# A three-stage perceiver block: half of the first pair's values ahead of its scores, other orders at four seams, identity transposes at the start

**Trace summary.** The page is one execution under the profiler, slowest core; times in us unless marked ns, Lnnn a source line. Parts: engine busy times, 40 slices in busy tenths (PEclk is TensorE's granted clock), DMA queues, the critical chain, the costliest instruction groups (busy, mean ns, idle before and its releaser), DMA issues.

```text
span 1295.7 us, 21249 instructions
## 1 busy us (share of the span) xinstructions
PE 1247.9 (96%) x7718; PEld 1057.9 (82%) x7718; DVE 1020.8 (79%) x1385; ACT 765.4 (59%) x953; POOL 340.3 (26%) x210
## 2 busy tenths in 40 slices
PE   4999999998999999989999999999999999999997
PEld 3799999998788888767888888888888888888885
DVE  5477777777566566656997699999999999999994
ACT  3576666666254454422223677777777777777772
POOL 1254444441113122102411122123222222221112
PEclk9989999999999999999999999999999999999999
DMA  7233333331111111016211799999999999999971
GB/s 241 81 96 100 99 98 98 98 100 31 58 33 57 41 32 41 18 66 259 73 57 57 294 420 413 382 376 359 383 361 372 377 362 368 375 368 386 366 278 20
DMA packets 77093, 262.22 MB, mean 202 GB/s; under 512 B 6848, under 2 KB 40288, under 8 KB 52352
## 3 DMA queue, kind: packets, MB, share of 16 engines
q1 hardware_dynamic: 73472, 253.33, 52.7%
q0 software_dynamic: 3584, 8.39, 2.9%
HBM read 253.04 MB, written 8.65 MB: 202 GB/s over the span
## 4 chain that ended last, share of the span: by engine, by line
PE 51%; issue 2%; DVE 1%; POOL 0%; ACT 0%; POOLq 0%; ACTq 0%; DVEq 0%
PE ps L43 16%; PE ps L45 16%; PE ps L44 16%; PE ps L1601 2%; PE ps L1586 1%; DVE c_slots_lo L1854 1%; POOL c_sgul L1923 0%; DVE c_htl L1849 0%; ACT c_wdh L1722 0%; ACT c_weh L1722 0%; POOLq L1464 0%; POOL c_sdl L1925 0%; DVE c_eo L1864 0%; DVE c_h L1845 0%; ACT all_xth L1687 0%
## 5 line engine op out<-in xcount | busy, mean ns | idle before, releaser
L1854 DVE TENSOR_TENSOR c_slots_lo<-c_slots,c_weh 128x2048 fp32r<-128x2048 f32 x128 | 287.7, 2288 | 9.3 <-ACT c_weh L1722 9.3
L1722 ACT ACTIVATE c_weh<-c_slots 128x2048 fp32r<-128x2048 f32 x128 | 238.1, 1909 | 3.2 <-PE ps L45 2.1
L43 PE MATMUL ps<-c_weh,c_xgtl 128*128 128x512 f32 x512 | 205.1, 401 | 0.0
L1722 ACT ACTIVATE c_wdh<-c_slots 128x2048 fp32r<-128x2048 f32 x64 | 122.8, 1919 | 135.4 <-PE ps L45 135.4
L45 PE MATMUL ps<-c_weh,c_xgth 128*128 128x512 f32 x512 | 200.0, 391 | 0.0
L44 PE MATMUL ps<-c_slots_lo,c_xgth 128*128 128x512 f32 x512 | 199.6, 390 | 0.0
L1854 DVE TENSOR_TENSOR c_slots_lo<-c_slots,c_wdh 128x2048 fp32r<-128x2048 f32 x64 | 146.3, 2286 | 0.0
L1948 POOL TENSOR_TENSOR c_pool_stand<-ident 128x1 f32<-128x1 f32 x16 | 31.8, 1986 | 332.3 <-DVE c_eo L1864 332.3
L45 PEld LDWEIGHTS ps<-c_weh,c_xgth 128*128 128x128 f32 x512 | 96.1, 188 | 20.7
L44 PEld LDWEIGHTS ps<-c_slots_lo,c_xgth 128*128 128x128 f32 x512 | 96.4, 188 | 18.4
L43 PEld LDWEIGHTS ps<-c_weh,c_xgtl 128*128 128x128 f32 x512 | 96.3, 188 | 18.0
(11 more groups left out here) (295 smaller groups left out, 3361.1 us busy)
## 6 DMA issues: line engine op xcount, KB each, us to landing
c_slots<-in_wg SPq DMA_DIRECT2D x64, 1024.0 KB, 7.0
c_slots<-in_wu SPq DMA_DIRECT2D x64, 1024.0 KB, 7.2
c_slots<-in_wd SPq DMA_DIRECT2D x64, 1024.0 KB, 7.0
ctxT_raw<-in_ctxT SPq DMA_DIRECT2D x32, 385.5 KB, 3.3
ctx_raw<-in_ctx SPq DMA_DIRECT2D x32, 384.0 KB, 3.2
x<-in_x SPq DMA_DIRECT2D x8, 256.0 KB, 6.6
b_wqk_raw<-in_attn_wq SPq DMA_DIRECT2D x8, 256.0 KB, 3.0
b_wqk_raw<-in_attn_wk SPq DMA_DIRECT2D x8, 256.0 KB, 3.5
```

Of the source, the lines that this page charges most:

```text
L43: pe.matmul(out, wl, xh, start=start, stop=False)
L1722: act.activation(hi, slots[n][:, a], ACT.Copy).then_inc(we_hi[a], 1)
L1854: dve.tensor_tensor(slots_lo[n][:, a], slots[n][:, a], hi.bitcast(F32), ALU.subtract).then_inc(we_lo[a], 1)
```

**Starting point.**

- median of 3 runs: 1297.25 us
- the profiled execution's own time; its span: 1297.51 us; 1295.7 us
- busy share of the span: TensorE, VectorE, ScalarE, GpSimd: 96%, 79%, 59%, 26%
- TensorE waits over the span, longest: layernormed tokens at the start: 15.5 us in 4 waits, longest 13.0 us
- low part of the turned probabilities, first stage: 5.3 us in 3 waits, longest 2.5 us
- start of the third stage (behind the barrier): 3.3 us in one wait
- TensorE clock granted: 80 to 84 us; 90 to 110 us: 0.50; 1.00
- TensorE clock granted: 345 to 350 us; 576 to 582 us; 582 to 610 us: 0.72; 0.72; 1.00

**Task.**

```
# x: (32, 32, 512) = 1024 tokens; context (32, 257, 384); all float32
x = x + cross_attention(layernorm(x), context, mask)   # 8 heads of 64, W_q, W_k, W_v, W_o, b_o
x = x + self_attention(layernorm(x))                   # 16 heads of 64 over 32 tokens each, rel_bias
h = layernorm(x)
scores = softmax(h @ gate_w.T).T                       # 16 experts
weight, idx = top_k(scores, 128)                       # each expert takes 128 tokens
expert = (gelu(h[idx] @ Wg.T) * (h[idx] @ Wu.T)) @ Wd.T * weight
x = x + scatter_add(expert) + (gelu(h @ Sg.T) * (h @ Su.T)) @ Sd.T
```

**Modification.** Six places are edited. At the start, the identity matrix gets a semaphore of its own, and TensorE transposes it 12 times as soon as it is there, 4 times behind the second turned token group and 6 times behind the fourth; nothing reads these results. In group 0 of the first stage, both halves of the split of the first probabilities move ahead of the second context's exponentials (ScalarE) and normalisation (VectorE). In the last group, the second of four bias copies moves behind the weight split, and the fourth to the end of the group. In the first pair of the second stage, the first half of the values stands ahead of the scores, and its weights are loaded and split ahead of the next pair's query and key weights. The turning of the seventh token group and its split move from the end of the second stage into the third, behind the first half of the router's logits.

```diff
+        def keep_busy(times):
+            for n in range(times):
+                pe.transpose(ps[:, 3, 0:P], ident[:, :], ident[:, :])
-        pe.wait_ge(const_in, 16)
+        pe.wait_ge(ident_in, 16)
+        keep_busy(12)
         for g in range(GH):
             turn_tokens(g)
+            keep_busy((0, 4, 0, 6)[g])
...
 # first stage, ScalarE and VectorE (group 0)
         def group(g, first, last):
-            split_probs(g, 0)
+            if not first:
+                split_probs(g, 0)
...
+        split_probs(0, 0)
         exponentials(0, 1)
...
         masked_max(0, 1)
+        split_probs(0, 0)
         normalise(0, 1)
...
 # first stage, ScalarE, last group
                 copy_bias(0)
-                copy_bias(1)
...
+                copy_bias(1)
                 copy_bias(2)
-                copy_bias(3)
...
             if last:
                 for n in range(4, G - 1):
                     split_next(n)
+                copy_bias(3)
...
 # second stage, SyncE loads; ScalarE and GpSimd swap split_wqk(1) and split_wv(0) alike
+        load_wv(0)
         load_wqk(1)
-        load_wv(0)
...
+        def turned_values(p, half):
+            for k in range(KD):
+                at = slice(half * 512, (half + 1) * 512)
+                mm = products(pe, ps[:, 4 + half, :], (wvh[:, k, :], wvl[:, k, :]), (xth[:, k, at], xtl[:, k, at]), k == 0, k == KD - 1)
+            mm.then_inc(vt_ps, 1)
-        def pair(p, last):
+        def pair(p, first, last):
+            if first:
+                pe.wait_ge(wv_lo, 1)
+                turned_values(p, 0)
             pe.wait_ge(qk_lo, 4 * p + 4)
...
             pe.wait_ge(wv_lo, p + 1)
             pe.wait_ge(ao_even, p)
-            for half in range(2):
...
+            if not first:
+                turned_values(p, 0)
+            turned_values(p, 1)
...
 # end of the second stage: TensorE; ScalarE and VectorE drop split_next(G - 2) alike
-        turn_next(G - 2)
...
 # third stage, TensorE
                 logits(0)
+                for k in range(KD):
+                    mm = pe.transpose(ps[:, 7, k * P:(k + 1) * P], xn[:, 0, k * P:(k + 1) * P], ident[:, :])
+                mm.then_inc(xt_ps, 1)
                 pe.wait_ge(xn_ready, 1)
...
-                pe.wait_ge(xt_lo, 1)
+                pe.wait_ge(xt_lo, 2)
                 mm = logits(1)
...
 # third stage, ScalarE (VectorE's low part likewise, for both groups)
-                act.wait_ge(xt_ps, 1)
-                act.activation(xth[:, :, (G - 1) * P:T], ps[:, 6, :].rearrange("p (k n) -> p k n", k=KD), ACT.Copy).then_inc(xt_hi, 1)
+                for n in range(2):
+                    act.wait_ge(xt_ps, n + 1)
+                    act.activation(xth[:, :, (G - 2 + n) * P:(G - 1 + n) * P], ps[:, 7 - n, :].rearrange("p (k n) -> p k n", k=KD), ACT.Copy).then_inc(xt_hi, 1)
                 split_shared(0, 0)
```

More of the change, by code:

```diff
@@ L177, in cross_attention @@
     x_in = [sem(f"x_in{g}") for g in range(G)]
-    const_in, mask_in, last_in, last_out = sem("const_in"), sem("mask_in"), sem("last_in"), sem("last_out")
-    w_in, wq_in = [sem(f"w_in{n}") for n in range(4)], [sem(f"wq_in{n}") for n in range(2)]
+    ident_in, const_in, mask_in, last_in, last_out = sem("ident_in"), sem("const_in"), sem("mask_in"), sem("last_in"), sem("last_out")
+    w_in, wq_in = [None] + [sem(f"w_in{n}") for n in range(1, 4)], [sem(f"wq_in{n}") for n in range(2)]
     wq_hi, wq_lo, wo_lo = sem("wq_hi"), sem("wq_lo"), sem("wo_lo")
@@ L229, in sync @@
             sp.dma_start(wq_raw[:, half, :], wq[n * D // 2:(n + 1) * D // 2].rearrange("(k p) n -> p k n", p=P)).then_inc(wq_in[n], 16)
-        sp.dma_start(ident[:, :], ident_dram).then_inc(const_in, 16)
+        sp.dma_start(ident[:, :], ident_dram).then_inc(ident_in, 16)
         for g in range(2, G):
@@ L483, in tensor @@
         pe.wait_ge(q_copied, 2 * XP)
-        pe.wait_ge(const_in, 48)
+        pe.wait_ge(const_in, 32)
         group(0, True, False)
@@ L894, in vector @@
         masked_max(0, 1)
+        split_probs(0, 0)
         normalise(0, 1)
-        dve.wait_ge(const_in, 48)
+        dve.wait_ge(const_in, 32)
         group(0, True, False)
@@ L942, in gpsimd @@
         pool.tensor_tensor(nxt.wqkl[:, :, :, :], nxt.wqk_raw[:, :, :, :], nxt.wqkh[:, :, :, :].bitcast(F32), ALU.subtract).then_inc(wqk_lo, 1)
-    ends = ((wo_done, G), (x_done, G), (next_hi, G - 1), (wqk_lo, 1))
+    ends = ((bias_turned, BPG), (wo_done, G), (x_done, G), (next_hi, G - 1), (wqk_lo, 1))
     return (sync, tensor, scalar, vector, gpsimd), next_lo, wqk_lo, ends
@@ L1105, in step @@
         def step(p):
-            pair(p, False)
+            pair(p, isinstance(p, int), False)
         steps(pe, NP - 1, step)
         pe.wait_ge(wo_lo, NP - 1)
-        pair(NP - 1, True)
+        pair(NP - 1, False, True)
         def turn_next(g):
@@ L1198, in scalar @@
         split_projected(0, 1, 1)
+        split_wv(0)
         split_wqk(1)
-        split_wv(0)
         act.wait_ge(zeroed, 2)
@@ L1229, in scalar @@
                 split_next(g - 2)
-        split_next(G - 2)
     def vector(dve):
@@ L1771, in _ @@
                 dve.tensor_scalar(xn[:, 1, :], x[:, g, :], mv[:, g, 0:1], rstd[:, g:g + 1], ALU.subtract, ALU.mult).then_inc(xn_ready, 1)
-                dve.wait_ge(xt_hi, 1)
-                dve.tensor_tensor(xtl[:, :, g * P:T], ps[:, 6, :].rearrange("p (k n) -> p k n", k=KD), xth[:, :, g * P:T].bitcast(F32), ALU.subtract).then_inc(xt_lo, 1)
+                for n in range(2):
+                    dve.wait_ge(xt_hi, n + 1)
+                    at = slice((G - 2 + n) * P, (G - 1 + n) * P)
+                    dve.tensor_tensor(xtl[:, :, at], ps[:, 7 - n, :].rearrange("p (k n) -> p k n", k=KD), xth[:, :, at].bitcast(F32), ALU.subtract).then_inc(xt_lo, 1)
                 dve.wait_ge(logit_ps, 1)
```

**Effect.** About level: a run takes 0.26% less time than it did.

The changed kernel took 1295.07 us (median of 12 runs, 1291.94 to 1296.22) against 1298.03 us for the kernel before on the same chip (12 runs, 1295.88 to 1299.85). The ratio is 0.9974 with a 95% interval of 0.9965 to 0.9984: faster by 2 to 4.5 us. The profiled execution spans 1292.2 us instead of 1295.7.

What follows compares the result with a forecast made beforehand. TensorE, busy for 96% of the span, was taken to bound the kernel. Minus 1.75, 0.5, 0.85 and 0.5, plus 0.2 and 0.4, made minus 3.0 us: 1294.3 us, range 1290.8 to 1297.2.

Steps and rivals of the forecast that it cites:

- Group 0: First stage: the first attention product's 2.55 us wait goes, VectorE's chain advances about 1.75 us, less slow clock adds 0.5.
- Head: Start of the kernel: warm transposes save some 0.5 us; VectorE's statistics bound the rest.
- Last group: First stage: one of two bias copies before the third output split leaves; the 1.76 us wait shrinks by about 0.85.
- First pair: Second stage: TensorE waits 2.4 us once instead of 1.41 and 0.99; nothing gained, 0.2 us added for the clock.
- Third stage: Its start still waits for a store; ScalarE's extra split of about 0.55 us delays the expert loads: plus 0.4 us.

**Why the prediction was right in total, and wrong in three of its terms.**

The main cause is the earlier split of group 0's first probabilities. With everything else of the change kept and only that split put back, the kernel took 1297.69 us against 1297.53 for the kernel before beside it (ratio 1.0004, 0.9994 to 1.0014). With the split alone it took 1294.88 against 1296.94 (0.9983, 0.9972 to 0.9994). The prediction, 3.0 us faster, met a ratio of 0.9974, some 3.4 us, but its terms did not all hold. That the sum came so near is partly luck: in the two profiles the head was 1.9 us worse than its term, and group 0 and the first pair were each 1.4 us better than theirs, the pair by a clock that comes and goes.

- **Group 0: mechanism right, size too small.** The prediction held that the 2.55 us wait would go, VectorE's chain would advance by 1.75 us, and the clock would add 0.5. The wait went. VectorE's chain advanced by 2.6 us (query split 9.91 us after the first turned probabilities before, 7.33 after), because the mask built next took 0.29 us instead of 1.82. Before, that mask began 0.16 us into a subtraction of GpSimd and lasted until its end; moved, it began within 0.03 us of an earlier one and was not held, while GpSimd's took 1.93 us instead of 1.73. The clock then gave between nothing and 1 us. Group 0 took 39.90 us before, 37.24 with the split alone, 36.24 in the changed kernel, and 38.85 with only the split put back.
- **Head: wrong in sign.** The warm transposes were to save 0.5 us. The head took 1.43 us longer. TensorE's first query products did run at full clock (0.23 us from one to the next instead of 0.43); the time was lost elsewhere. The transposes let ScalarE finish its copy of the first context 0.24 us earlier, GpSimd's subtraction started 0.08 us ahead of VectorE's instead of 0.18 us behind, and VectorE's took 2.63 us instead of 1.22. With GpSimd made to wait for it, that step took 1.21 us and the head 48.40 us instead of 50.09, with the same transposes. Without any transposes the head took 48.66 to 49.01 us in three executions, so by these profiles the transposes as such were worth 0.3 to 0.6 us, near the forecast, and the collision that they set off took more. The page "SBUF — State Buffer" of the Trainium skill (section "SBUF: two separate sides") says that a GpSimd operation that reads SBUF and a VectorE operation with two SBUF inputs contend for one shared port pair, that the first to start keeps it for its whole instruction, and that the other is blocked. The traces agree: GpSimd's subtraction ran until 21.00 us (19.36 and 1.64), and VectorE's ended 1.07 us later, about its own 1.22. In time for the whole kernel this loss is smaller than the runs can resolve: the kernel without the transposes was 0.9973 of before, the changed one 0.9974.
- **Last group: right.** One bias copy fewer ahead of the third output split was to save 0.85 us; the wait fell from 1.76 to 1.01 us and the stretch, up to the group's output projection, from 31.99 to 31.21. Over the seven executions the old order took 31.98 and 31.99 us, the new one 31.21 to 31.24 in four and 32.05 in one that ran partly at half clock.
- **First pair: the waits were counted right, the clock was not.** The prediction saw one wait of 2.4 us for two of 1.41 and 0.99, no gain, and 0.2 us of clock lost. One of 2.55 came. At full clock the old order takes 31.42 us and the new one 31.71. But the profiled execution of the kernel before ran seven value products at half clock, and the changed one none, which made the pair 1.16 us shorter. That comes and goes with the same order: the old one ran none, seven or thirteen products at half clock in three executions, and the new one fell to it in one of four. Part of a difference of two profiles is such luck.
- **Third stage: size near, reason only partly.** 0.4 us were to be lost through ScalarE's extra split, that of the moved token group; the stretch grew from 33.32 to 33.67 us. ScalarE's next split did come 0.68 us later after the stage's start, but in this execution TensorE's wait for the second weights shrank from 0.52 to 0.23 us: the time went into TensorE's own work, four transposes (0.43 us) more. The barrier came no sooner, as forecast (5.60 and 5.61 us). In the four other executions with the moved transposes the stretch took 34.02 to 36.27 us, in the other one without them 33.55. Three executions can be compared because the router's first products took the same 4.8 us in them: 33.55 without the moved transposes, 34.02 and 34.21 with them, 0.5 to 0.7 us more. The longest, 36.27, is another matter: there ScalarE waited for the second weights' landing until 32.66 us into the stage, in the six others until 29.66 to 30.90. No run changed this part alone, so its cost is not shown more closely.

Also open: how often the clock falls in either order of group 0 and of the first pair. Seven executions show that it varies, not how often.

**What to carry to other kernels.**

An early link in a chain between engines is worth taking off when the engine it frees is the one waited for next; count what the freed engine then stops running into as well. Before making an engine faster that is off the path, look for two other engines that work side by side in SBUF right behind it: an order of start that differed by 0.1 us cost VectorE 1.4 us here, and the transposes' gain with it. And before a difference of two profiles is put down to the program, the granted clock of the same stretch should be compared in several executions.

**What was not expected of the hardware.**

- Two subtractions on VectorE and GpSimd that overlap cost the later one about what was left of the other: VectorE's 1.22 us became 2.63 to 2.65 in three executions, GpSimd's 1.64 to 1.67 became 2.55 to 2.56 in three others. VectorE's mask, from bytes to float32, took 1.82 and 1.83 us where the profile has it begin 0.16 and 0.17 us into such a subtraction (two executions), and 0.29 us where it has it begin 0.02 to 0.03 us into one (five); there GpSimd's took 1.93 us instead of 1.73.
- After the same waits (1.41 and 0.97 to 0.99 us, with the scores between), TensorE ran none, seven or thirteen products at 1.2 GHz before it returned to 2.4, in three programs with the same order there. The page "TensorE: Matmul & The Clock Gate" of the Trainium skill (section "What's actually happening") says that one kernel shows different counts of slow matmuls at its start from run to run. The traces agree in kind, with none, seven and thirteen of them, here in the middle of the kernel.
- The landing of the third and fourth token groups moved by 1.5 us between executions: VectorE's statistics of them, released by it, began at 8.61 to 10.12 us, those of the first two at 3.33 to 3.61 us.
